# Three of four expert down-projection pairs from 16-bit halves, with the gate and up weights loaded in two parts

**Profile.** One profiled execution on the slowest core, in us unless ns is written; L12 is line 12 of the kernel. 1 busy time (PEld: TensorE's weight loads), 2 busy tenths in 40 slices (PEclk: granted clock), 3 DMA queues, 4 the chain that ended last, 5 costly groups with the idle time before them and its releaser, 6 DMA issues.

```text
span 466.2 us, 10763 instructions
## 1 busy us (share of the span) xinstructions
PE 431.3 (93%) x4022; PEld 384.1 (82%) x4022; DVE 350.6 (75%) x629; ACT 264.0 (57%) x669; POOL 198.4 (43%) x228
## 2 busy tenths in 40 slices
PE   6998899999999989999979998999999999999990
PEld 3667688988898878887758798999999999999980
DVE  3399999999999996017996885888777777766620
ACT  2775576897789864556410055455666556555620
POOL 1359556868654212220000621955445444444422
PEclk9799999999999999999998999999999999999996
DMA  8912464000000000000000189888888888897411
GB/s 273 327 53 67 162 281 181 13 13 1 11 13 11 1 13 13 13 23 9 0 0 1 30 265 362 302 312 300 288 303 323 314 315 303 299 312 286 114 20 14
DMA packets 18057, 69.27 MB, mean 149 GB/s; under 512 B 4356, under 2 KB 10990, under 8 KB 13542
## 3 DMA queue, kind: packets, MB, share of 16 engines
q1 hardware_dynamic: 11974, 61.01, 35.4%
q0 software_dynamic: 4608, 5.41, 5.7%
q10 hardware_dynamic: 1440, 2.37, 1.4%
HBM read 63.42 MB, written 5.33 MB: 147 GB/s over the span
## 4 chain that ended last, share of the span: by engine, by line
PE 47%; issue 8%; DVE 7%; POOL 3%; DMA 3%; ACT 2%; POOLq 0%; ACTq 0%; DVEq 0%
PE bank L1605 19%; PE bank L1616 13%; PE bank L1402 4%; DMA wex_s<-in_wex 3%; PE bank L1512 3%; PE bank L1373 2%; DVE wproj_s L1108 2%; DVE scratch L1125 2%; PE bank L1627 1%; POOL rstd L478 1%; PE bank L1360 1%; PE bank L1583 1%; PE bank L1387 1%; DVE late L1177 1%; POOL out_rows L580 1%
## 5 line engine op out<-in xcount | busy, mean ns | idle before, releaser
L580 POOL DMA_INDIRECT out_rows<-scratch,slot_s x32 | 52.0, 1625 | 85.6 <-DMA out_rows<-scratch,slot_s 63.8
L1616 PE MATMUL bank<-scratch,wex_s 128*128 128x148 f32 x512 | 77.7, 295 | 0.5 <-DVE scratch L1217 0.5
L569 POOL DMA_INDIRECT xg<-token_rows,slot_g x32 | 41.3, 1292 | 72.2 <-DVE slot_g L1190 63.3
L1616 PEld LDWEIGHTS bank<-scratch,wex_s 128*128 128x128 f32 x512 | 67.6, 190 | 1.0 <-DVE scratch L1217 1.0
L883 ACT ACTIVATE scratch<-bank 128x296 f32<-128x296 f32 x64 | 26.7, 417 | 66.6 <-PE bank L1605 65.5
L1605 PE MATMUL bank<-scratch,wfc_s 128*128 128x148 f16 x512 | 52.6, 227 | 0.3 <-DVE wproj_s L1108 0.3
L1605 PE MATMUL bank<-scratch,wsh_s 128*128 128x148 f16 x512 | 52.7, 227 | 0.0
L1605 PE MATMUL bank<-scratch,wproj_s 128*128 128x148 f16 x256 | 50.6, 227 | 0.0
L1108 DVE SCALAR_TENSOR_TENSOR wproj_s<-wex_s,wfc_s 128x512 f16<-128x512 f32 x64 | 40.4, 683 | 12.1 <-ACT wfc_s L866 12.1
L1217 DVE SCALAR_TENSOR_TENSOR scratch<-bank,scratch 128x296 f32<-128x296 f32 x64 | 29.5, 461 | 26.5 <-ACT scratch L883 26.3
L982 DVE TENSOR_TENSOR scratch<-qk 128x2048 f32<-128x2048 f32 x20 | 44.9, 2289 | 0.1
(11 more groups left out here) (196 smaller groups left out, 956.2 us busy)
## 6 DMA issues: line engine op xcount, KB each, us to landing
wex_s<-in_wex SPq DMA_DIRECT2D x16, 2048.0 KB, 8.0
wex_s<-in_wex SPq DMA_DIRECT2D x16, 1024.0 KB, 8.3
patch_s<-in_patches SPq DMA_DIRECT2D x5, 384.0 KB, 3.1
token_rows<-y_s SPq DMA_DIRECT2D x10, 128.0 KB, 1.7
out_rows<-h_all SPq DMA_DIRECT2D x5, 256.0 KB, 6.7
wex_s<-in_wfc SPq DMA_DIRECT2D x1, 1024.0 KB, 5.4
wproj_s<-in_wproj SPq DMA_DIRECT2D x1, 1024.0 KB, 7.4
wsh_s<-in_wsh SPq DMA_DIRECT2D x1, 1024.0 KB, 6.7
```

The costliest lines, as they stand in the source:

```text
L569: gp.indirect_dma_start(xg[b][:], None, rows, bass.IndirectOffsetOnAxis(slot_g[b][:], 0))\
L580: gp.indirect_dma_start(out, bass.IndirectOffsetOnAxis(slot_s[b][:], 0), eo[b], None, compute_op=ALU.add).then_inc(scattered, 16)
L1616: last = pe.matmul(ps_down[k][:, 0:C], wex_s[s.par][:, lo:lo + P], hexT[:, m, :], start=(m == 0), stop=(m == MC - 1))
```

**Old kernel.**

| what | value |
|---|---|
| time, three runs | 469.14, 470.16, 465.72 us; median 469.14 us |
| the profiled execution's own time | 468.19 us |
| span of its records | 466.2 us |
| granted TensorE clock, mean | 0.98 |
| busy: TensorE / VectorE / ScalarE / GpSimd | 431.3 / 350.6 / 264.0 / 198.4 us |
| busy share: TensorE / VectorE / ScalarE / GpSimd | 93% / 75% / 57% / 43% |
| in the chain of work that ended last | TensorE 47% of the span |
| HBM read / written | 63.42 / 5.33 MB |

**Reference program.**

```python
scores = jax.nn.softmax(logits, axis=-1).T
topk_weight, topk_idx = jax.lax.top_k(scores, C)
xg = flat_x[topk_idx]
g = jnp.einsum('ecd,eid->eci', xg, Wg)
u = jnp.einsum('ecd,eid->eci', xg, Wu)
h = jax.nn.gelu(g, approximate=False) * u
eo = jnp.einsum('eci,edi->ecd', h, Wd)
eo = eo * topk_weight[..., None]
flat_out = jnp.zeros_like(flat_x).at[topk_idx.reshape(-1)].add(eo.reshape(-1, d))
```

**Change tried.** The down weights and the hidden activations of some pairs are now split in two 16-bit halves like gate and up, and TensorE makes three 16-bit products for each float32 one: pairs 0, 1 and 2 in the last eleven experts, pairs 0 and 1 in the first five. ScalarE makes the rounded halves, VectorE the remainders. The weighing of the outputs goes from VectorE to ScalarE. Gate and up weights lie in HBM in another order of eighths, so that two contiguous transfers of 1 MB bring what pairs 0 and 1 and what pairs 2 and 3 need; each half is awaited, split and used on its own. The float32 copy of the turned tokens goes, since VectorE now takes the remainder straight from PSUM, and small copies of slots and weights are joined, two to one. The order of the work on ScalarE and VectorE within an expert is new.

```diff
+PIECES = (0, 2, 4, 6, 1, 3, 5, 7)
+FOUND_LATE = 5
+def in_halves(n):
+    return (0, 1) if isinstance(n, int) and n < FOUND_LATE else (0, 1, 2)
...
+            def load_half_gu(s, e, h):
+                mine = slice(h * WGU // 2, (h + 1) * WGU // 2)
+                sp.dma_start(wex_s[s.par][:, mine], wex[e, :, mine]).then_inc(gu_in[s.par][h], 16)
...
             def next_gu(s):
-                sp.wait_ge(wlo_made, s.times(HALVES, -HALVES))
-                load_gu(s, s.n)
+                for h in range(2):
+                    sp.wait_ge(wlo_made, s.times(HALVES, (h - 3) * HALVES // 2))
+                    load_half_gu(s, s.n, h)
...
             def turn_x(s):
                 act.wait_ge(x_turned, s.times(1, 1))
-                act.activation(xgT[s.par].rearrange("p k c -> p (k c)"), ps_xt[:, 0:KC * C],
-                               ACT.Copy, scale=SPLIT).then_inc(xgT_made, 1)
...
+            def halve_down(s, some):
+                act.wait_ge(dn_in[s.par], s.half * 16 + 16)
+                for i, p in list(enumerate(in_halves(s.n)))[some]:
+                    act.sem_inc(a_passed, 1)
+                    act.activation(d16[i][0], wex_s[s.par][:, WGU + p * 2 * D:WGU + (p + 1) * 2 * D], ACT.Copy,
+                                   scale=SPLIT).then_inc(dhi_made, 1)
+
+            def halve_hidden(s, p):
+                if p in in_halves(s.n):
+                    i = in_halves(s.n).index(p)
+                    act.wait_ge(ehid_made, s.times(PAIRS, p + 1))
+                    act.activation(h16[i][0], hexT[:, 2 * p:2 * p + 2, :], ACT.Copy).then_inc(hhi_made, 1)
+
+            def weigh(s):
+                if not (isinstance(s.n, int) and s.n < 2):
+                    act.wait_ge(scattered, s.times(32, -32))
+                act.wait_ge(e_turned, s.times(1, 1))
+                act.wait_ge(weight_made, s.times(1, 1))
+                for k in range(2):
+                    act.sem_inc(a_passed, 1)
+                    act.activation(eo[2 * s.par + k][0:HC], ps_ot[0:HC, k * D:(k + 1) * D], ACT.Copy,
+                                   scale=weight[s.par][:, k:k + 1]).then_inc(eo_made, 1)
+
             def expert(s, first, last):
+                split = lambda *pieces: split_w(s.off(1), () if last else pieces)
+                halve_down(s, slice(0, 2))
                 gelu_e(s, 0)
+                halve_down(s, slice(2, None))
+                split(0)
+                halve_hidden(s, 0)
                 if not first:
                     copy_eoT(s.off(-1))
-                for p in range(PAIRS):
-                    if p:
-                        gelu_e(s, p)
-                    if p == 2 and not last:
-                        turn_x(s.off(1))
-                    if not last:
-                        split_w(s.off(1), BESIDE_PAIR[p])
+                split(1)
+                gelu_e(s, 1)
+                split(2)
+                halve_hidden(s, 1)
+                split(3)
+                if not first:
+                    weigh(s.off(-1))
+                split(4)
+                gelu_e(s, 2)
+                if not last:
+                    turn_x(s.off(1))
+                split(5)
+                halve_hidden(s, 2)
+                split(6, 7)
+                gelu_e(s, 3)
...
-            def weigh(s):
+            def rest_of_down(s, some):
+                for i, p in list(enumerate(in_halves(s.n)))[some]:
+                    ve.wait_ge(dhi_made, halves_by(s, i + 1))
+                    ve.sem_inc(v_passed, 1)
+                    ve.scalar_tensor_tensor(d16[i][1], wex_s[s.par][:, WGU + p * 2 * D:WGU + (p + 1) * 2 * D], SPLIT, d16[i][0],
+                                            ALU.mult, ALU.subtract).then_inc(dlo_made, 1)
+
+            def rest_of_hidden(s, p):
+                if p in in_halves(s.n):
+                    i = in_halves(s.n).index(p)
+                    ve.wait_ge(hhi_made, halves_by(s, i + 1))
+                    ve.tensor_tensor(h16[i][1], hexT[:, 2 * p:2 * p + 2, :], h16[i][0], ALU.subtract).then_inc(hlo_made, 1)
 
             def expert(s, first, last, q=None):
...
+                rest_of_down(s, slice(0, 2))
+                hidden(s, 0)
+                rest_of_down(s, slice(2, None))
                 take_weight(s)
                 if not last:
                     copy_slot(s.off(2))
...
+                split(0)
+                rest_of_hidden(s, 0)
+                split(1)
+                hidden(s, 1)
+                if not first:
+                    place(s.off(-1))
+                split(2)
+                rest_of_hidden(s, 1)
+                if q is not None:
+                    tokens(q)
+                split(3, 4)
+                hidden(s, 2)
+                if nxt:
+                    split_x(s.off(1))
+                split(5)
+                rest_of_hidden(s, 2)
+                split(6, 7)
+                hidden(s, 3)
+                if q is not None and q < E // 2 - 1:
+                    hot(q + 1)
...
             def gate_up(s, p):
+                if p % 2 == 0:
+                    pe.wait_ge(wlo_made, s.times(HALVES, HALVES // 2 if p == 0 else HALVES))
                 if p == 0:
-                    pe.wait_ge(wlo_made, s.times(HALVES, HALVES))
                     pe.wait_ge(xlo_made, s.times(1, 1))
...
             def down(s, p):
                 if p == 0:
                     pe.wait_ge(dn_in[s.par], s.half * 16 + 16)
-                pe.wait_ge(ehid_made, s.times(PAIRS, p + 1))
...
+                if p in in_halves(s.n):
+                    i = in_halves(s.n).index(p)
+                    pe.wait_ge(dlo_made, halves_by(s, i + 1))
+                    pe.wait_ge(hhi_made, halves_by(s, i + 1))
+                    for b in range(2):
+                        if b:
+                            pe.wait_ge(hlo_made, halves_by(s, i + 1))
+                        for x in range(2):
+                            for k in range(KC):
+                                for a in range(2 - b):
+                                    lo = x * D + k * P
+                                    last = pe.matmul(ps_down[k][:, 0:C], d16[i][a][:, lo:lo + P], h16[i][b][:, x, :],
+                                                     start=(p == x == a == b == 0), stop=False)
+                else:
...
```

More of the change, by code:

```diff
@@ L50 @@
 WEX = WGU + MC * D
-SCRATCH = max(H * D, (2 * KC + 4 + MC + KC + 2 * KC) * C + 4 * D)
+SCRATCH = max(H * D, (2 * KC + 4 + MC + KC + 6) * C + 4 * D)
 EPS = 1e-5
@@ L63, with halved @@
 HALVES = 8
+HSPLIT = 4.0
+DSCALE = HSPLIT * SPLIT
+PIECES = (0, 2, 4, 6, 1, 3, 5, 7)
+FOUND_LATE = 5
+def in_halves(n):
+    return (0, 1) if isinstance(n, int) and n < FOUND_LATE else (0, 1, 2)
+def halved(n):
+    return sum(len(in_halves(k)) for k in range(n))
 COL_LN1W, COL_LN1B, COL_LN2W, COL_LN2B, COL_FCB = 0, 2, 4, 6, 8
@@ L271, in w16 @@
             return as16(wqkv_s)[:, (piece - 6) * n16:(piece - 5) * n16]
-        slot_g = [sb(f"slot_g{b}_{k}", [HR, 1], U32) for b in range(2) for k in range(2)]
-        slot_s = [sb(f"slot_s{b}_{k}", [HR, 1], U32) for b in range(2) for k in range(2)]
+        slot_g = [sb(f"slot_g{b}", [HR, 2], U32) for b in range(2)]
+        slot_s = [sb(f"slot_s{b}", [HR, 2], U32) for b in range(2)]
         assert T + 2 * (HR - HC) <= TP
-        weight = [sb(f"weight{b}_{k}", [HC, 1]) for b in range(2) for k in range(2)]
-        xg = [sb(f"xg{b}_{k}", [HR, ROW]) for b in range(2) for k in range(2)]
+        weight = [sb(f"weight{b}", [HC, 2]) for b in range(2)]
+        xg = [sb(f"xg{b}", [HR, 2, ROW]) for b in range(2)]
         taken = 0
@@ L287, in part @@
             return scratch[:, taken - n:taken]
-        xgT = [part(KC * C).rearrange("p (k c) -> p k c", k=KC) for _ in range(2)]
         x16 = [[part(KC * C // 2).bitcast(F16).rearrange("p (k c) -> p k c", k=KC) for _ in range(2)] for _ in range(2)]
@@ L292, in vit_tower @@
         hexT = part(MC * C).rearrange("p (m c) -> p m c", m=MC)
+        h16 = [[part(C).bitcast(F16).rearrange("p (m c) -> p m c", m=2) for _ in range(2)] for _ in range(3)]
+        d16 = [[flat3(x_all)[:, (2 * i + b) * D:(2 * i + b + 1) * D].bitcast(F16) for b in range(2)] for i in range(3)]
         eoT = part(KC * C).rearrange("p (k c) -> p k c", k=KC)
@@ L305, in vit_tower @@
         rest_in, var_made, root_made = sem("rest_in"), sem("var_made"), sem("root_made")
-        gu_in = [sem(f"gu_in{b}") for b in range(2)]
+        gu_in = [[sem(f"gu_in{b}{h}") for h in range(2)] for b in range(2)]
         dn_in = [sem(f"dn_in{b}") for b in range(2)]
@@ L350, in vit_tower, with halves_by @@
         down_done, eoT_made, e_turned, eo_made = sem("down_done"), sem("eoT_made"), sem("e_turned"), sem("eo_made")
-        scattered, weight_made = sem("scattered"), sem("weight_made")
-        FOUND_LATE = 5
-        BESIDE_PAIR = (range(0, 3), range(3, 6), range(6, 8), ())
+        scattered, weight_made, place_made = sem("scattered"), sem("weight_made"), sem("place_made")
```

(92 more changed lines are left out.)

**Estimate beforehand.** The prediction took TensorE to set the pace in late experts, all three engines standing near 10.3 us after the change. Gains of 4.4, 1.5 and 1.5 us gave 469.1 - 7.4 = 461.7 us, range 454.5 to 470.

**Effect.** The edit hardly moved the run time (-0.46%).

The changed kernel takes 465.28 us (median of 15 runs, 464.02 to 468.25), the kernel before 468.14 us in the same series (median of 15, 465.72 to 470.16). The ratio is 0.9954 with a 95% interval of 0.9932 to 0.9976: about 2 us less (the medians differ by 2.9), where 7 were forecast. The profiled execution took 465.1 us, its span is 463.2.

What follows compares the result with a forecast made beforehand.

Steps and rivals of the forecast that it cites:

- the three gains that the forecast added up: Over the whole kernel: 4.4 us from eleven late experts, about 1.5 from the first experts, 1.5 from the third expert's weights.
- What TensorE saves: On TensorE, a down pair from halves takes 0.78 us in place of 1.05, so three pairs save 0.82 us per expert.
- What the helpers get: Per late expert, splits, roundings, remainders and moved weighings bring VectorE from 8.02 to 10.2 us and ScalarE from 6.80 to 10.6.
- The period of a late expert: In eleven late experts, a period near 10.7 us in place of 11.11, with all three engines near 10.3: 4.4 us less.
- The first five experts: With two down pairs from halves, the first experts bring about 1.5 us of the 2.7 that TensorE saves there.
- The third expert's weights: The 12.43 us in which the chain waits for these weights shrinks, as splitting begins on the first half: 1.5 us less.
- The strongest way to the other side: In late experts, each down pair waits for its remainder: period 11.6 us, kernel 475 us; slower by over 1% given 0.14.
- the 3 us that the forecast counted on elsewhere: Outside the late experts: about 1.5 us from the first experts and 1.5 from the wait for the third expert's weights.

**Why the prediction was wrong.**

The forecast was 461.7 us, 7.4 less than before; measured were 465.28 against 468.14, a ratio of 0.9954, so about 2 us. The time lies in the range of 454.5 to 470, but two of the three gains that the forecast added up did not come. The main cause of the outcome: the gate and up loads in two parts gained about 3.0 us of the part with the experts, and the rest of the change gave 1.7 of them back, mostly because the down products from halves filled VectorE until TensorE had to wait for it.

*What TensorE saves.* The forecast took 0.78 us for a down pair from halves in place of 1.05. That is what the trace shows where nothing waits.

*What the helpers get.* Forecast were 10.2 us of VectorE and 10.6 of ScalarE per late expert, of which there are eleven; the trace has 10.18 and 9.68. VectorE's sum was right. ScalarE's was too high, as the forecast itself allowed: operations back to back overlap, and two roundings of weights take 1.13 us and not 2 x 0.64.

*The period of a late expert: the step that failed.* TensorE's products would fit in 10.29 us, and the forecast added 0.4 for the three engines' waits on each other: 10.7 us in place of the 11.11 before, eleven times, so 4.4 us. Measured are 11.12 us, nothing gained. Three things stand in its place.

- VectorE, busy 8.02 us of an expert before and 10.18 after, became the engine that TensorE waits for. Its queue and ScalarE's pass work to and fro, and pair 2's halves come late, so an expert without other trouble takes 10.85 us and not the 10.29 of TensorE's products. With VectorE's remainders of pair 2 cut to an eighth or less (which leaves out part of the reference), loops written out and half of the down weights loaded, an expert took 10.50 us, with the same work on TensorE and ScalarE. Moving the weighing of the outputs on ScalarE out of the way did not shorten the kernel (466.76 us): the wait went to the next pair. With the third pair back to float32 products the kernel took 463.02 us, 2.3 us less than with the change: the third pair costs more than the 0.27 us per expert that it saves on TensorE.
- In four of ten late experts the engines' loops over the experts jump back, and these take 0.4 to 0.65 us more than the others (the one with the late down weights, named below, 1.1). The forecast had no such term, and the kernel before gave no sign of one: its late experts took 11.06 to 11.16 us with and without a jump. With the loops written out ten late experts took 109.0 us in place of 111.2, and the kernel 463.68.
- ScalarE needs the down weights at the start of an expert, where TensorE needed them some 4.7 us later. Once they landed 1.65 us late, and that expert took 11.96 us. DMA is not much more of it than that: with half of the down weights loaded (again without part of the reference) the busy share of the DMA engines fell from 0.92 to 1.00 down to 0.84 to 0.89, and the experts went on alternating between 10.86 and 11.29 us.

*The first five experts*, with two pairs from halves, were to gain 1.5 us. This term failed too: the first expert lost 1.48 us, and the third to fifth together gained 0.26. In the first one VectorE, which there also finds the slots of later experts, was busy 12.10 of 14.51 us before and 15.64 of 15.99 after; that it is the cause is read from the trace.

*The third expert's weights.* TensorE waited for them before, in the stretch between the turning of the first and of the second expert's outputs. Forecast were 1.5 us less; that stretch fell from 14.52 to 12.30, so 2.2 us. This is the main cause of the gain that was measured: with the two transfers alone, and down products as before, the kernel took 464.92 us, ratio 0.9909, and the stretch 11.92 us. The mechanism was right, and its size too small.

*The strongest way to the other side*, by which gelu, rounding and remainders queue behind the splits until a late expert takes 11.6 us and the kernel 475, named the right mechanism. It came in part, with 11.12 us, of which the loop jumps are another share; the 475 also left out the 3 us that the forecast counted on elsewhere.

So the change is two changes. The loads in two parts gain about 3 us of the part with the experts; all else in the change (the halves of the down pairs, the weighing on ScalarE, the new order) gives 1.7 of them back, by the traces: 1.5 in the first expert, 0.4 in the second, 0.7 in the late ones, less 0.8 in the early ones and in the last. These are not run one by one, but for the third pair.

What stays open is why an expert took 10.50 and not 10.29 us with VectorE relieved, and which engine's loop edge costs most: all three loops were written out at once. VectorE's jump is not needed for it: at the last of the four edges VectorE leaves its loop and does not jump back, and that expert took 11.27 us, the one before it with a jump 11.28.

**What to carry to other kernels.**

When work moves from the engine that sets the pace to helpers, and their sums come within a few per cent of the new pace, count on no gain from the last step: here an expert with two pairs of four from halves took TensorE's own 10.56 us where nothing else was late, and the third pair, with VectorE at 10.18 of an estimated 10.29 us, made it slower (10.85). Test the parts of a mixed change alone; here the plain split of a transfer, with each half used on its own, gained as much as the whole. And an input that a helper must prepare is needed earlier than when the last engine took it straight: move its load as well.

**What the runs showed of the hardware.**

A loop edge cost time here where TensorE had to wait just ahead of it. These are TensorE's rows at one edge of the changed kernel, and then at the same edge with the third pair back to float32 products:

```profile
393.32 0.95 PE L1711 MATMUL bank<-scratch,x_all 128*128 128x148 f16 x8
394.51 0.30 PE L1693 MATMUL bank<-scratch,wsh_s 128*128 128x148 f16 x2 [0.23 <-DVE wtok_s L1174]
```

```profile
392.29 1.22 PE L1718 MATMUL bank<-scratch,wex_s 128*128 128x148 f32 x8
393.35 0.29 PE L1693 MATMUL bank<-scratch,wsh_s 128*128 128x148 f16 x2
```

In the changed kernel TensorE waits at the halves of the pair ahead of the edge, and stood 0.23 to 0.27 us at each of the four edges (1.0 us in all). The profile names a remainder of VectorE as the releaser, but with the loops written out no such wait is left, and with the weighing moved the same idle time is called issue. Where that pair is float32 TensorE did not wait for it, and the next product began 1.06 us after its 8 products had begun, with no gap; in the kernel before it never waited ahead of an edge either, and experts with and without one took the same 11.1 us. The Trainium skill (Advanced Engine Details and Errata, Engine Queue Depths) gives TensorE a queue of 64 instructions. One reading of the rows is that a jump goes unseen while such a queue still holds products, and shows where it has just run empty; no trace shows the queue. The Trainium skill (Runtime: NRT & Kernel Launch, Instruction fetch mechanics) says that a taken branch to a target outside the loaded pages has to fetch it by DMA. This trace does not bear that out as the cause: the instruction queues moved nothing from 348 to 431 us, where all four edges lie.

The two profiled executions differ ahead of the experts, where the change does nothing. Windows of 2 us, the kernel before and then the changed one:

```profile
242.00:244.00 2.00, 0.75 (x5) 0.37 (x4) 1.66 (x8) 0.30 (x1) 0.00 (x0) 1.00 0.00 0
244.00:246.00 2.00, 0.90 (x14) 0.79 (x14) 1.21 (x5) 0.00 (x0) 0.00 (x0) 1.00 0.00 0
246.00:248.00 2.00, 2.00 (x18) 1.65 (x15) 1.47 (x6) 0.00 (x0) 0.00 (x0) 0.56 0.03 8
248.00:250.00 2.00, 2.00 (x7) 1.64 (x6) 1.90 (x7) 0.00 (x0) 0.00 (x0) 0.59 0.00 0
```

```profile
246.00:248.00 2.00, 2.00 (x23) 1.82 (x21) 1.42 (x5) 0.00 (x0) 0.00 (x0) 1.00 0.04 8
248.00:250.00 2.00, 2.00 (x11) 1.76 (x10) 1.86 (x7) 0.00 (x0) 0.00 (x0) 1.00 0.00 0
```

From 242 to 246 us TensorE was busy for 0.75 and 0.90 of each 2 us in the one execution, and for 0.76 and 0.90 in the other. Then its granted clock fell to the lower of its two levels (1.2 GHz) for most of 246 to 250 us in the first and not in the second, and by the first gate and up product the first was 1.7 us behind. So 1.7 of the 3.0 us between these two spans lie ahead of the change, and single executions of such kernels are better compared stretch by stretch.
